# Cross attention's queries projected in the first output stage, and a new order of cross attention

## The chip, the cores and the metric

The program runs on one core of a Trainium2 chip. The metric is the time of one execution in microseconds, measured on the device; the kernel before takes 3669.41 us (median of 3 runs, 3668.03 to 3670.81).

The engines: PE is TensorE (matmuls and transposes), DVE VectorE, ACT ScalarE, POOL GpSimd, SP the engine that issues most of the DMAs here. PEld are TensorE's weight loads, which overlap its matmuls.

## The reference

One decoder layer with its norms behind the sums, over 32 batches of 100 tokens, width 512, all in float32:

```python
x = layernorm(x + self_attention(x))                     # 16 heads, 4 key/value groups, head size 128
q = rmsnorm(x @ Wq + bq, qn_w); k = rmsnorm(ctx @ Wk + bk, kn_w); v = ctx @ Wv + bv
scores = q @ k.T / sqrt(128) + mask                      # 361 context keys a batch
x = layernorm(x + softmax(scores) @ v @ Wo)              # cross attention
x = layernorm(x + experts(x))                            # the best 2 of 8 experts for each token
```

Here `rmsnorm(a, w)` is `a * rsqrt(mean(a * a) + 1e-6) * w` over each head's 128 values.

## The kernel before

The program is a row of stages, each a block of its own with a barrier between: `attention` for self attention, `output_and_norm` (output projection, residual, norm), `attention` again for cross attention, a second output projection that also routes, and the experts. Heads and normed tokens go through device memory between the stages.

Each float32 operand is split into a high part that TensorE takes in one pass (written by ACT) and a low remainder (written by DVE); `three_products` (lines 53 to 55) adds high x high, low x high and high x low. A 512-wide projection of one tile is thus 4 x 3 matmuls of 128x512.

`output_and_norm` works on 25 tiles of 128 tokens: 16 heads x 3 matmuls a tile into one of two accumulators (`acc`), then residual and norm on DVE and POOL while TensorE works on the next tile. Its weights come in four loads of 1 MB into four staging buffers.

`attention` in its cross form works on one batch of 100 tokens at a time. The stages of a batch have short names: `x` transposes the tokens, `ctx` the context (one tile of up to 128 keys each), `q0` to `q3`, `k0` to `k2`, `v0` to `v2` project, `sqq` and `sqk` make the norms (squares on ACT, the rest on POOL), `qT` and `kT` transpose q and k, `s` makes one group's scores (4 heads), `l` scales them, adds the mask and takes the maximum (DVE, two heads at a time), `e` is the exponential (ACT) and the division by the sum (POOL), `pT` transposes the probabilities (three tiles of keys), `pv` multiplies them with v, `o` stores. The digits are the group, the tile or the half; a prime marks work for the next batch. `CROSS_ORDER` lists them, and **every engine goes through the one list, doing its part of each stage**, with semaphores for what comes from other engines. So an instruction is late if its data is late, or if one ahead of it in its own engine's queue is.

PSUM has eight banks: two `work` banks shared in turn by the stages `x ctx q qT k kT v`, four for one group's scores, two for `pT` and `pv`. A `work` stage may begin on PE when DVE has finished with the `work` stage before the last (`work_free`, line 408). The scores of a head may be overwritten when `l` has read them (`s_free`). `pT_hi` and `pT_lo` have one buffer in cross attention, so ACT splits a group's `pT` only after the `pv` of the group before.

```python
WORK = ("x", "ctx", "q", "qT", "k", "kT", "v")
    BANKS = 2 if cross else 4
                    if kind in WORK:
                        wait(pe, work_free, at(WORK) - BANKS + 1)
                        ps = work[place % BANKS]
```

Of the kernel before, what the change touches and what calls it, by code (L numbers as in the profile page):

```python
# [19 lines left out]
F32 = mybir.dt.float32  # L20
# [153 lines left out]
def stages(text):  # L174
# [18 lines left out]
    pT00 pT01 s1 l10 q2 pT02 e10 l11 sqq2 q3 qT2 pv0 e11 qT3 sqq3 o0 s2 l20 ctx0' pT10 ctx1' pT11 e20 l21  # L193
    pT12 ctx2' x0' s3 e21 pv1 k0' o1 pT20 l30 pT21 k1' sqk0' e30 pT22 sqk1' l31 k2' q0' e31 sqk2' pv2 qT0'
    o2 q1' sqq0' pT30 kT0' pT31 kT2' pT32 sqq1' kT1' s0' qT1' pv3 l00' l01' o3 e00' v0' e01' v2' v1' kT3'
# [7 lines left out]
def attention(nc, ctx, tag, x, context, weights, biases, norm_weights, mask, heads_out, consts, sems):  # L203
# [11 lines left out]
    wq, wk, wv = weights  # L215
    GW = PER_GROUP * HEAD_DIM
    KV0 = HEADS * HEAD_DIM
# [11 lines left out]
    X_DONE = [("x", n) for n in range(X_PARTS)]  # L229
    PARTS = 2 if cross else 1  # L230
# [11 lines left out]
    p_sb = sbuf(nc, scope, f"{tag}_p", [P, 2, PER_GROUP, keys])  # L242
    x_raw = sbuf(nc, scope, f"{tag}_x_raw", [P, MODEL])
    x_hi = sbuf(nc, scope, f"{tag}_x_hi", [P, MODEL_TILES, SEQ], F32R)
    x_lo = sbuf(nc, scope, f"{tag}_x_lo", [P, MODEL_TILES, SEQ], F32R)
# [6 lines left out]
    if cross:  # L252
# [4 lines left out]
        bq_sb = sbuf(nc, scope, f"{tag}_bq", [P, HEADS * HEAD_DIM])  # L257
# [6 lines left out]
    q_tok = sbuf(nc, scope, f"{tag}_q_tok", [P, 2, GW])  # L264
# [8 lines left out]
    neg_max = sbuf(nc, scope, f"{tag}_neg_max", [P, 2, PER_GROUP])  # L273
    row_sum = sbuf(nc, scope, f"{tag}_row_sum", [P, 2, PER_GROUP])
    inv_sum = sbuf(nc, scope, f"{tag}_inv_sum", [P, 2, PER_GROUP])
# [20 lines left out]
    x_in = sem("x_in")  # L296
    c_in = [sem(f"c_in{t}") for t in range(KT if cross else 0)]
# [10 lines left out]
    by_rows = {"q": wq, "k": wk, "v": wv}  # L308
# [36 lines left out]
    with nc.Block() as block:  # L345

        @block.sync
        def _(sp):
            if cross:
                for n in range(2):  # L350
                    sp.dma_start(nw_sb[:, n:n + 1], norm_weights[n].rearrange("(p a) -> p a", a=1)).then_inc(small_in, 16)
                sp.dma_start(bk_sb[:, :], biases[1].partition_broadcast(P)).then_inc(small_in, 16)

            def load_later():

                sp.dma_start(bq_sb[:, :], biases[0].partition_broadcast(P)).then_inc(later_in, 16)
                sp.dma_start(mask_sb[0:SEQ, :], mask).then_inc(later_in, 16)
                sp.dma_start(bv_sb[:, :], biases[2].rearrange("(g p) -> p g", p=P),
                             allow_slow_non_contiguous=True).then_inc(later_in, 16)

            def load_batch(j):
                sp.dma_start(x_raw[0:SEQ, :], x[j]).then_inc(x_in, 16)
                if cross:
                    for t, (k0, kn) in enumerate(key_tiles):
                        sp.dma_start(c_raw[0:kn, t, :], context[j, k0:k0 + kn, :]).then_inc(c_in[t], 16)

            load_batch(0)
# [6 lines left out]
            for i, stages in order.runs(sp, kept=2):  # L374
                load = not isinstance(i, int) or i < BATCH - 2
                for kind, index, j, at, place in order.walk(i, stages):
# [3 lines left out]
                    if kind == "ctx" and load:  # L380
                        sp.wait_ge(work_full, at(WORK) + 1)
                        k0, kn = key_tiles[index]
                        sp.dma_start(c_raw[0:kn, index, :], context[j + 1, k0:k0 + kn, :]).then_inc(c_in[index], 16)
# [10 lines left out]
        def _(pe):  # L394
# [9 lines left out]
            for i, stages in order.runs(pe):  # L404
                for kind, index, j, at, place in order.walk(i, stages):
# [13 lines left out]
                    elif kind == "ctx":  # L419
                        pe.wait_ge(c_in[index], 16 * (j + 1))  # L420
                        kn = key_tiles[index][1]
                        for t in range(MODEL_TILES):
                            last = pe.transpose(ps[:, t * kn:(t + 1) * kn], c_raw[0:kn, index, t * P:(t + 1) * P],
# [5 lines left out]
                    elif kind in ("k", "v"):  # L429
                        k0, kn = key_tiles[index]  # L430

                        pe.wait_ge(work_free, order.upto(WORK, [("ctx", index)] if cross else X_DONE, j))
# [14 lines left out]
                    elif kind == "s":  # L447
                        g, n = index, unit(j, index)

                        pe.wait_ge(work_free, order.upto(WORK, [("qT", g), ("kT", g)], j))  # L450
# [9 lines left out]
                    elif kind == "pT":  # L460
# [8 lines left out]
                        for h in range(PER_GROUP):  # L469
                            last = pe.transpose(turn[t % 2][0:kn, h * SEQ:(h + 1) * SEQ],  # L470
                                                p_sb[0:SEQ, g % 2, h, k0:k0 + kn], ident[0:SEQ, 0:SEQ])
# [15 lines left out]
        def split_place(kind, index):  # L487
# [4 lines left out]
            if kind == "ctx":  # L492
                k0, kn = key_tiles[index]
                return c_hi[:, :, k0:k0 + kn], c_lo[:, :, k0:k0 + kn], MODEL_TILES * kn, MODEL_TILES, P
# [19 lines left out]
        def _(act):  # L514
# [7 lines left out]
            for i, stages in order.runs(act):  # L522
                for kind, index, j, at, place in order.walk(i, stages):
# [19 lines left out]
                    elif kind == "e":  # L543
# [9 lines left out]
                        for h in part_heads(part):  # L553
                            if cross:
                                last = act.activation(p_sb[0:SEQ, g % 2, h, :], p_sb[0:SEQ, g % 2, h, :], ACT.Exp,  # L555
                                                      bias=neg_max[0:SEQ, g % 2, h:h + 1],
                                                      accum_out=row_sum[0:SEQ, g % 2, h:h + 1])
                            else:
                                last = act.activation(p_sb[0:SEQ, g % 2, h, :], head_scores(g, h, keys), ACT.Exp,  # L559
                                                      scale=norms[0:SEQ, g, h:h + 1],  # L560
                                                      accum_out=row_sum[0:SEQ, g % 2, h:h + 1])
# [9 lines left out]
                    elif kind == "o":  # L571
# [4 lines left out]
                        if cross and isinstance(j, int) and j == 0:  # L576
                            act.wait_ge(later_in, 48)
# [7 lines left out]
        def _(dve):  # L585
# [21 lines left out]
            for i, stages in order.runs(dve):  # L607
                for kind, index, j, at, place in order.walk(i, stages):
# [13 lines left out]
                    elif kind in ("q", "k"):  # L622
# [7 lines left out]
                        if cross:  # L630
                            if isinstance(j, int) and j == 0 and kind == "q":
                                dve.wait_ge(later_in, 48)
# [1094 lines left out]
```

## Time and profile before

| | |
|---|---|
| median of 3 runs | 3669.41 us |
| the profiled execution | 3670.52 us, its span 3668.8 us |
| granted TensorE clock, mean | 0.97 |
| PE busy | 3409.0 us (93%) |
| DVE, ACT, POOL busy | 1940.2, 1950.0, 1651.1 us |
| ACT, high part of a 512-wide v tile | 0.597 us each |
| DVE, low part of a 512-wide v tile; add of the bias to q | 0.692; 0.689 us each |
| DVE, low part of a pT tile; of kT | 0.569; 0.588 us each |
| ACT, high part of kT | 0.559 us each |
| heads of cross attention stored, 200 KB in runs of 400 bytes | 2.5 us from issue to landing |
| a 512 KB piece of self attention's weights | 3.7 us from issue to landing |
| a 1 MB load of heads in the first output stage | 6.2 us from issue to landing |

### The profile page before, as it was taken

The page shows a single profiled execution, that of the slowest core. Times are in us where ns is not written, and L with a number is a line of the kernel's source. Part 1 is how long each engine was busy: PE and PEld are TensorE (multiplying, and loading weights), DVE is VectorE, ACT ScalarE, POOL GpSimd, SP SyncE. Part 2 cuts the span into 40 slices and gives each one's busy share as a digit, 9 for nine tenths or more (in the row PEclk, how much of TensorE's full clock was granted, in tenths as well). Part 3 has the DMA queues.
Part 4 walks back from the last instruction along what each step waited for, and adds up shares of the span by engine and source line. Part 5 has one row for each costly group of instructions (what it writes and reads, how often), then busy time and mean ns, then how long its engine had stood idle before and what let it go on. Part 6 is the DMA issues. An engine that isn't in the chain of part 4 may idle for free. (4 is left out here: it accounts for less than half of the span.)

```text
span 3668.8 us, 67308 instructions
## 1 busy us (share of the span) xinstructions
PE 3409.0 (93%) x19203; PEld 2818.9 (77%) x19203; DVE 1940.2 (53%) x3575; ACT 1950.0 (53%) x7141; POOL 1651.1 (45%) x2063
## 2 busy tenths in 40 slices
PE   8999999999899699999999999999999889978990
PEld 6777777777688588888888888888888768857880
DVE  4333333333443466666666666666666644435446
ACT  6666666666211366656665666566656521214442
POOL 3555555455000155555555555555555525442441
PEclk9999999999899899999999999999999989989995
DMA  3111111111554311101110111011101054435337
GB/s 96 34 38 38 36 37 37 38 34 34 179 151 141 117 38 37 36 26 37 35 36 26 38 34 36 26 38 34 36 26 38 16 172 125 122 91 161 123 120 297
DMA packets 333952, 258.13 MB, mean 70 GB/s; under 512 B 150425, under 2 KB 275584, under 8 KB 333742
## 3 DMA queue, kind: packets, MB, share of 16 engines
q1 hardware_dynamic: 315886, 214.02, 20.1%
q0 software_dynamic: 10784, 29.95, 2.5%
q10 hardware_dynamic: 7200, 13.11, 1.0%
q8 instruction: 46, 0.75, 0.1%
q14 instruction: 36, 0.29, 0.0%
HBM read 169.87 MB, written 87.16 MB: 70 GB/s over the span
## 5 line engine op out<-in xcount | busy, mean ns | idle before, releaser
L689 POOL TENSOR_TENSOR cross_inv_sum<-cross_row_sum,neg_one 100x2 f32<-100x2 f32 x256 | 178.2, 696 | 533.1 <-ACT cross_p L555 533.1
L555 ACT ACTIVATE cross_p<-cross_p,cross_neg_max 100x361 f32<-100x361 f32 x512 | 300.9, 591 | 127.0 <-DVE cross_neg_max L651 127.0
L692 POOL TENSOR_TENSOR cross_p<-cross_p,cross_inv_sum 100x722 f32<-100x722 f32 x256 | 356.1, 1391 | 20.0
L569 ACT ACTIVATE cross_pT_hi<-cross_turn 128x400 fp32r<-128x400 f32 (+1 forms) x384 | 185.6, 502 | 253.1 <-PE cross_turn L470 252.6
L53 PE MATMUL cross_work<-cross_w_hi,cross_c_hi 128*128 128x512 f32 (+1 forms) x768 | 309.7, 403 | 11.0 <-DVE cross_v_lo L621 7.2
L53 PE MATMUL self_work<-self_w_hi,self_x_hi 128*100 128x512 f32 x768 | 312.3, 407 | 8.1 <-ACT self_w_hi L518 6.0
L55 PE MATMUL self_work<-self_w_hi,self_x_lo 128*100 128x512 f32 x768 | 304.7, 397 | 0.0
L54 PE MATMUL self_work<-self_w_lo,self_x_hi 128*100 128x512 f32 x768 | 304.4, 396 | 0.0
L55 PE MATMUL cross_work<-cross_w_hi,cross_c_lo 128*128 128x512 f32 (+1 forms) x768 | 303.9, 396 | 0.0
L54 PE MATMUL cross_work<-cross_w_lo,cross_c_hi 128*128 128x512 f32 (+1 forms) x768 | 303.2, 395 | 0.0
L647 DVE SCALAR_TENSOR_TENSOR cross_p<-cross_scores,cross_norms,cross_mask 100x361 f32<-100x361 f32 x512 | 278.0, 585 | 0.0
L659 DVE TENSOR_TENSOR cross_pT_lo<-cross_turn,cross_pT_hi 128x400 fp32r<-128x400 f32 (+1 forms) x384 | 215.5, 569 | 45.6 <-ACT cross_pT_hi L569 38.9
L651 DVE TENSOR_REDUCE cross_neg_max<-cross_p 100x2 f32<-100x722 f32 x256 | 231.8, 905 | 8.9
L675 POOL TENSOR_TENSOR cross_norms<-cross_means,neg_half 100x4 f32<-100x4 f32 (+2 forms) x224 | 225.5, 1007 | 23.4 <-POOL cross_means L670 10.4
L470 PE MATMUL cross_turn<-ident,cross_p 100*128 100x100 f32 (+1 forms) x1536 | 194.8, 256 | 33.5 <-DVE cross_pT_lo L659 27.4
L470 PEld LDWEIGHTS cross_turn<-ident,cross_p 100*128 100x128 f32 (+1 forms) x1536 | 165.1, 151 | 71.0 <-DVE cross_pT_lo L659 34.3
L689 POOL TENSOR_TENSOR self_inv_sum<-self_row_sum,neg_one 100x4 f32<-100x4 f32 x128 | 128.8, 1007 | 195.1 <-ACT self_p L559 195.1
L659 DVE TENSOR_TENSOR self_pT_lo<-self_turn,self_pT_hi 100x400 fp32r<-100x400 f32 x128 | 73.3, 573 | 261.0 <-ACT self_pT_hi L569 261.0
L53 PE MATMUL cross_work<-cross_w_hi,cross_x_hi 128*100 128x512 f32 x512 | 205.8, 402 | 0.0
L55 PE MATMUL cross_work<-cross_w_hi,cross_x_lo 128*100 128x512 f32 x512 | 201.7, 394 | 0.0
L54 PE MATMUL cross_work<-cross_w_lo,cross_x_hi 128*100 128x512 f32 x512 | 199.6, 390 | 0.0
L559 ACT ACTIVATE self_p<-self_scores,self_norms 100x100 f32<-100x100 f32 x512 | 167.9, 340 | 46.4 <-PE self_scores L55 24.2
(268 smaller groups left out, 10077.3 us busy)
## 6 DMA issues: line engine op xcount, KB each, us to landing
heads<-self_o SPq DMA_DIRECT2D x128, 200.0 KB, 2.4
heads<-cross_o SPq DMA_DIRECT2D x128, 200.0 KB, 2.5
self_out_h_raw<-heads SPq DMA_DIRECT2D x24, 1024.0 KB, 6.2
cross_out_h_raw<-heads SPq DMA_DIRECT2D x24, 1024.0 KB, 6.4
cross_c_raw<-in_ctx SPq DMA_DIRECT2D x64, 256.0 KB, 3.2
experts_picked<-answers SPq DMA_DIRECT2D x25, 512.0 KB, 7.8
cross_c_raw<-in_ctx SPq DMA_DIRECT2D x32, 210.0 KB, 2.8
self_x_raw<-in_x SPq DMA_DIRECT2D x32, 200.0 KB
```

The lines of the kernel that those rows point to most:

```text
L53: pe.matmul(out, sh, mh, start=first, stop=False)
L54: pe.matmul(out, sh, ml, start=False, stop=False)
L55: return pe.matmul(out, sl, mh, start=False, stop=last)
L470: last = pe.transpose(turn[t % 2][0:kn, h * SEQ:(h + 1) * SEQ], p_sb[0:SEQ, g % 2, h, k0:k0 + kn], ident[0:SEQ, 0:SEQ])
L555: last = act.activation(p_sb[0:SEQ, g % 2, h, :], p_sb[0:SEQ, g % 2, h, :], ACT.Exp, bias=neg_max[0:SEQ, g % 2, h:h + 1], accum_out=row_su ...
L569: act.activation(pT_hi[0:kn, g % NBUF, t, :], turn[t % 2][0:kn, 0:PER_GROUP * SEQ], ACT.Copy).then_inc(pT_hi_ready, 1)
L647: dve.scalar_tensor_tensor(p_sb[0:SEQ, g % 2, h, :], head_scores(g, h, keys), norms[0:SEQ, g, h:h + 1], mask_sb[0:SEQ, :], ALU.mult, ALU.a ...
L651: dve.tensor_reduce(neg_max[0:SEQ, g % 2, heads.start:heads.stop], p_sb[0:SEQ, g % 2, heads.start:heads.stop, :], AX, ALU.max, negate=True ...
L659: dve.tensor_tensor(pT_lo[0:kn, g % NBUF, t, :], turn[t % 2][0:kn, 0:PER_GROUP * SEQ], f32(pT_hi[0:kn, g % NBUF, t, :]), ALU.subtract).the ...
L675: pool.tensor_tensor(norms[0:rows, slot, :], means[0:rows, slot, :], neg_half[0:rows, 0:4], ALU.pow).then_inc(norm_ready, 1)
L689: pool.tensor_tensor(inv_sum[0:SEQ, g % 2, here], row_sum[0:SEQ, g % 2, here], neg_one[0:SEQ, 0:len(heads)], ALU.pow).then_inc(inv_ready, 1)
L692: pool.tensor_tensor(p_sb[0:SEQ, g % 2, here, :], p_sb[0:SEQ, g % 2, here, :], inv_sum[0:SEQ, g % 2, here].unsqueeze(2).to_broadcast([SEQ, ...
```

## The change

The query projection of cross attention moves into the stage before it. `output_and_norm` becomes `output_norm_and_query`: behind each tile's norm it transposes the 128 normed tokens, projects all 16 heads, adds the bias, takes the norms, transposes q and stores q's high and low part and the norms in device memory. The output projection of the next tile stands between. The stage is written out for all 25 tiles without a loop, its weights come in 16 pieces of 512 KB through two staging buffers, heads in quarters with one buffer.

Cross attention loses `x`, `q`, `sqq` and `qT`. It loads q of a group (`Q`, on SP) when the same group's scores of the batch before have been read; `s` waits for that load. `ctx` now makes one tile of 128 features over all 361 keys, four a batch instead of three by keys. The probabilities have four buffers instead of two, and the order is new:

```diff
 CROSS_ORDER = """
-    pT00 pT01 s1 l10 q2 pT02 e10 l11 sqq2 q3 qT2 pv0 e11 qT3 sqq3 o0 s2 l20 ctx0' pT10 ctx1' pT11 e20 l21
...
+    pT00 pT01 l11 ctx0' ctx1' e11 ctx2' ctx3' pT02 pv0 o0 Q0' Q1' k0' pT10 pT11 s2 sqk0' l20 pT12 e20 l21 pv1 e21 o1
+    s3 l30 k1' e30 l31 pT20 pT21 e31 k2' Q2' Q3' pT22 sqk1' pv2 o2 pT30 pT31 sqk2' pT32 pv3 o3 v0' kT0' kT1' kT2' kT3'
+    s0' l00' e00' l01' v1' e01' s1' l10' e10' v2'
 """
+    P_BUFS = GROUPS if cross else 2
+            def load_queries(j, g):
+                wait(sp, s_free, PER_GROUP * (unit(j - 1, g) + 1))
+                heads, tokens = slice(g * PER_GROUP, (g + 1) * PER_GROUP), bass.ds(j * SEQ, SEQ)
+                for kept, tile in zip(queries, (f32(q_hi[:, g, :]), f32(q_lo[:, g, :]))):
+                    sp.dma_start(tile.rearrange("p (h s) -> p h s", h=PER_GROUP), kept[:, heads, tokens]
+                                 ).then_inc(q_in[g], 16)
+                sp.dma_start(q_norms[0:SEQ, g, :], queries[2][tokens, heads]).then_inc(q_in[g], 16)
...
+                            pe.wait_ge(work_free, order.upto(WORK, [("kT", g)], j))
+                            pe.wait_ge(q_in[g], 48 * (j + 1))
...
-                k0, kn = key_tiles[index]
-                return c_hi[:, :, k0:k0 + kn], c_lo[:, :, k0:k0 + kn], MODEL_TILES * kn, MODEL_TILES, P
+                return c_hi[:, index, :], c_lo[:, index, :], keys, None, P
```

The new stage, cut to the order of its work (`project` is the output projection, `turn_tile` the transposes of the normed tokens, `turn_q` those of q; ACT and DVE follow with the parts of the same names):

```diff
+            def load_part(k):
+                if k >= W_SLOTS:
+                    sp.wait_ge(w_lo_ready, k - W_SLOTS + 1)
+                sp.dma_start(stage[:, k % W_SLOTS, :, :], parts[k][0]).then_inc(w_in[k % W_SLOTS], 16)
...
+            for n in range(TILES):
+                if n + 2 < TILES:
+                    for c in range(CHUNKS):
+                        load_heads(n + 2, c)
+                    load_res(n + 2)
+                for g in range(GROUPS):
+                    store_q(n, g)
...
+            for k in range(O_PARTS, len(parts)):
+                split_part(k)
+                if 2 <= k - O_PARTS < 2 + CHUNKS:
+                    split_heads(1, k - O_PARTS - 2)
+            for n in range(TILES):
+                store(n)
+                split_x(n)
+                for g in range(GROUPS):
+                    square_q(n, g)
+                    if g >= 1:
+                        split_q(n, g - 1)
+                    if n + 2 < TILES:
+                        split_heads(n + 2, g)
+                split_q(n, GROUPS - 1)
...
+            def turn_q(n, g):
+                u = n * GROUPS + g
+                pe.wait_ge(q_ready, u + 1)
+                wait(pe, qT_ready, u - 1)
...
+            project(0, 0, HEADS)
+            for n in range(TILES):
+                if n + 1 < TILES:
+                    project(n + 1, 0, 2 * CHUNK)
+                turn_tile(n)
+                if n + 1 < TILES:
+                    project(n + 1, 2 * CHUNK, HEADS)
+                for g in range(GROUPS):
+                    query(n, g)
+                    if g >= 1:
+                        turn_q(n, g - 1)
+                turn_q(n, GROUPS - 1)
```

What the new order does to the queues is seen at three places. The first is PE in cross attention's loop where the context is transposed (`cross_c_raw`), before, with the probabilities' transposes (`cross_p`) and those of x (`cross_x_raw`):

```order
L423 MATMUL cross_work<-ident,cross_c_raw 128x128 x4
L470 MATMUL cross_turn<-ident,cross_p 128x100 x4
L423 MATMUL cross_work<-ident,cross_c_raw 128x128 x4
L470 MATMUL cross_turn<-ident,cross_p 128x100 x4
L470 MATMUL cross_turn<-ident,cross_p 105x100 x4
L423 MATMUL cross_work<-ident,cross_c_raw 128x105 x4
L416 MATMUL cross_work<-ident,cross_x_raw 128x100 x4
```

and the same place on PE in the changed kernel:

```order
L488 MATMUL cross_turn<-ident,cross_p 128x100 x8
L437 MATMUL cross_work<-ident,cross_c_raw 128x128 x2
L437 MATMUL cross_work<-ident,cross_c_raw 128x105
L437 MATMUL cross_work<-ident,cross_c_raw 128x128 x2
L437 MATMUL cross_work<-ident,cross_c_raw 128x105
L437 MATMUL cross_work<-ident,cross_c_raw 128x128 x2
L437 MATMUL cross_work<-ident,cross_c_raw 128x105
L437 MATMUL cross_work<-ident,cross_c_raw 128x128 x2
L437 MATMUL cross_work<-ident,cross_c_raw 128x105
L488 MATMUL cross_turn<-ident,cross_p 105x100 x4
```

Three context tiles stood between other transposes; now four follow one another, each in the next of the two `work` banks.

The second is DVE at that place in the changed kernel, from the split of `v2` (`cross_v_lo`) over those of `pT00` and `pT01` (`cross_pT_lo`), `l11` (`cross_p`, `cross_neg_max`) and the context (`cross_c_lo`) to the bias of `k0` (`cross_k_tok`):

```order
L638 TENSOR_TENSOR cross_v_lo<-cross_work,cross_v_hi 105x512
L675 TENSOR_TENSOR cross_pT_lo<-cross_turn,cross_pT_hi 128x400 x2
L663 SCALAR_TENSOR_TENSOR cross_p<-cross_scores,cross_q_norms,cross_mask 100x361 x2
L667 TENSOR_REDUCE cross_neg_max<-cross_p 100x2
L638 TENSOR_TENSOR cross_c_lo<-cross_work,cross_c_hi 128x361 x4
L675 TENSOR_TENSOR cross_pT_lo<-cross_turn,cross_pT_hi 105x400
L648 TENSOR_TENSOR cross_k_tok<-cross_work,cross_bk 128x512
```

The half `l11` stands ahead of all four context tiles.

The third is PE where k is transposed (`cross_k_tok`), before:

```order
L470 MATMUL cross_turn<-ident,cross_p 128x100 x4
L444 MATMUL cross_work<-ident,cross_k_tok 128x128 x2
L444 MATMUL cross_work<-ident,cross_k_tok 128x105
L470 MATMUL cross_turn<-ident,cross_p 128x100 x4
L444 MATMUL cross_work<-ident,cross_k_tok 128x128 x2
L444 MATMUL cross_work<-ident,cross_k_tok 128x105
L470 MATMUL cross_turn<-ident,cross_p 105x100 x4
L444 MATMUL cross_work<-ident,cross_k_tok 128x128 x2
L444 MATMUL cross_work<-ident,cross_k_tok 128x105
```

and now, behind the last product of `v0` and ahead of the scores `s0`:

```order
L55 MATMUL cross_work<-cross_w_hi,cross_c_lo 128x512
L458 MATMUL cross_work<-ident,cross_k_tok 128x128 x2
L458 MATMUL cross_work<-ident,cross_k_tok 128x105
L458 MATMUL cross_work<-ident,cross_k_tok 128x128 x2
L458 MATMUL cross_work<-ident,cross_k_tok 128x105
L458 MATMUL cross_work<-ident,cross_k_tok 128x128 x2
L458 MATMUL cross_work<-ident,cross_k_tok 128x105
L458 MATMUL cross_work<-ident,cross_k_tok 128x128 x2
L458 MATMUL cross_work<-ident,cross_k_tok 128x105
L53 MATMUL cross_scores<-cross_k_hi,cross_q_hi 100x362
```

The four `kT` were spread among other work; now they stand in a row between `v0` and `s0`.

## Rows read from the trace of the kernel before

In the stretches the columns are the stretch, its length, the busy time of PE, PEld, DVE, ACT and POOL with the number of instructions, the granted clock, the DMA share and GB/s. In the views in time order a row is the start, the duration, engine, line, operation, output and input, and the count of instructions in a run.

**Rows 1.** Busy time: output stage, cross start, loop, last batch (stretch us, length, busy (instructions))

```profile
927.00:1219.70 292.70, 274.92 (x1200) 226.73 (x1200) 117.36 (x132) 55.91 (x32) 18.25 (x50) 0.97 0.49 149
1219.70:1277.00 57.30, 35.53 (x139) 27.25 (x140) 29.89 (x49) 27.51 (x83) 15.52 (x17) 0.74 0.56 169
1277.00:2900.50 1623.50, 1598.37 (x9178) 1355.16 (x9177) 1075.71 (x1798) 1019.78 (x3689) 864.59 (x1023) 1.00 0.12 33
2900.50:2941.00 40.50, 29.07 (x158) 24.93 (x156) 21.51 (x36) 19.17 (x60) 14.81 (x16) 0.83 0.06 16
```

**Rows 2.** PE in time order, x transposes of batches 1 and 31 (start us, us)

```profile
1294.13 0.51 PE L416 MATMUL cross_work<-ident,cross_x_raw 100*128 100x100 f32 x4
...
2865.01 0.51 PE L416 MATMUL cross_work<-ident,cross_x_raw 100*128 100x100 f32 x4
```

**Rows 3.** PE in time order, one batch of the loop

```profile
1883.43 0.40 PE L53 MATMUL cross_work<-cross_w_hi,cross_x_hi 128*100 128x512 f32 x1
...
1886.21 0.35 PE L53 MATMUL cross_turn<-cross_pT_hi,cross_v_hi 128*128 128x400 f32 x1
...
1887.85 0.51 PE L438 MATMUL cross_work<-ident,cross_q_tok 100*128 100x100 f32 x4
...
1905.87 0.47 PE L444 MATMUL cross_work<-ident,cross_k_tok 128*128 128x128 f32 x3
1906.18 0.85 PE L470 MATMUL cross_turn<-ident,cross_p 100*128 100x100 f32 x8
1906.81 0.39 PE L53 MATMUL cross_scores<-cross_k_hi,cross_q_hi 128*100 128x362 f32 x1
...
1908.86 0.39 PE L53 MATMUL cross_work<-cross_w_hi,cross_x_hi 128*100 128x512 f32 x1
```

**Rows 4.** DVE in time order, the same batch

```profile
1892.54 0.58 DVE L618 SCALAR_TENSOR_TENSOR cross_k_lo<-cross_work,cross_kw,cross_k_hi 128x361 fp32r<-128x361 f32 x1
1893.04 0.56 DVE L659 TENSOR_TENSOR cross_pT_lo<-cross_turn,cross_pT_hi 128x400 fp32r<-128x400 f32 x1
...
1897.12 1.09 DVE L647 SCALAR_TENSOR_TENSOR cross_p<-cross_scores,cross_norms,cross_mask 100x361 f32<-100x361 f32 x2
...
1899.06 1.08 DVE L647 SCALAR_TENSOR_TENSOR cross_p<-cross_scores,cross_norms,cross_mask 100x361 f32<-100x361 f32 x2
```

**Rows 5.** ACT in time order, the same batch

```profile
1893.33 0.50 ACT L569 ACTIVATE cross_pT_hi<-cross_turn 105x400 fp32r<-105x400 f32 x1
1893.73 0.30 ACT L540 ACTIVATE cross_square<-cross_q_tok 100x128 f32<-100x128 f32 x1
...
1894.90 0.55 ACT L531 ACTIVATE cross_k_hi<-cross_work,cross_kw 128x361 fp32r<-128x361 f32 x1
...
1912.60 0.59 ACT L555 ACTIVATE cross_p<-cross_p,cross_neg_max 100x361 f32<-100x361 f32 x1
1913.76 0.29 ACT L540 ACTIVATE cross_square<-cross_q_tok 100x128 f32<-100x128 f32 x1
```

**Rows 6.** POOL in time order, the same batch

```profile
1883.94 0.20 POOL L670 TENSOR_TENSOR cross_means<-cross_sums,qk_eps 128x4 f32<-128x4 f32 x1
...
1886.31 0.70 POOL L689 TENSOR_TENSOR cross_inv_sum<-cross_row_sum,neg_one 100x2 f32<-100x2 f32 x1
...
1888.43 0.20 POOL L670 TENSOR_TENSOR cross_means<-cross_sums,qk_eps 105x4 f32<-105x4 f32 x1
```

**Rows 7.** Groups of splits of self attention's weight pieces (count: ns min/median/max, starts)

```profile
L518 ACT ACTIVATE self_w_hi<-self_w_stage x12: 1038/1056/1122, 7.7 to 39.2; 128x1024 fp32r<-128x1024 f32 x12
...
L602 DVE TENSOR_TENSOR self_w_lo<-self_w_stage,self_w_hi x12: 1212/1226/2062, 8.8 to 40.5; 128x1024 fp32r<-128x1024 f32 x12
```

**Rows 8.** Busy time of short stretches around the clock's falls

```profile
1252.80:1255.00 2.20, 0.29 (x4) 0.07 (x2) 2.20 (x5) 1.75 (x10) 0.74 (x2) 1.00 0.58 172
1256.20:1259.40 3.20, 3.20 (x15) 3.01 (x14) 1.11 (x2) 1.50 (x9) 1.20 (x2) 0.56 0.39 114
3324.00:3328.00 4.00, 1.97 (x16) 1.73 (x16) 3.02 (x6) 2.45 (x5) 0.00 (x0) 1.00 1.09 286
```

More of the change, by code:

```diff
@@ L229, in attention @@
     X_DONE = [("x", n) for n in range(X_PARTS)]
+    C_DONE = [("ctx", m) for m in range(MODEL_TILES)]
     PARTS = 2 if cross else 1
@@ L630, in _ @@
                         if cross:
-                            if isinstance(j, int) and j == 0 and kind == "q":
-                                dve.wait_ge(later_in, 48)
-                            bias = bq_sb[0:rows, index * GW:(index + 1) * GW] if kind == "q" else bk_sb[0:rows, :]
-                            dve.tensor_tensor(dst, work[place % BANKS][0:rows, :], bias, ALU.add).then_inc(work_free, 1)
+                            dve.tensor_tensor(dst, work[place % BANKS][0:rows, :], bk_sb[0:rows, :],
+                                              ALU.add).then_inc(work_free, 1)
                         else:
@@ L785, in store @@
-            def store(n, b):
-                act.wait_ge(normed_ready, n + 1)
-                act.dma_start(out[bass.ds(n * P, P), :], normed[:, b, :]).then_inc(stored[b], 16)
-            for n, b, j in tiles(act):
-                if not isinstance(n, int) or n > 0:
-                    act.wait_ge(h_in[b], j * 16 + 16)
-                    wait(act, acc_full, n - 1)
-                    act.activation(h_hi[:, b, :, :], h_raw[:, b, :, :], ACT.Copy).then_inc(hi_ready, 1)
-                if not isinstance(n, int) or n > 1:
-                    store(n - 2, b)
@@ new lines, in _ @@
+            for k in range(O_PARTS, len(parts)):
+                split_part(k)
+                if 2 <= k - O_PARTS < 2 + CHUNKS:
[10 more added lines that the diff above has]
+                split_q(n, GROUPS - 1)
@@ new lines, in _ @@
+            for kind, k in split_order():
+                if kind == "h":
+                    split_heads(0, k)
+                else:
+                    split_part(k)
+            for k in range(O_PARTS, len(parts)):
+                split_part(k)
+                if 2 <= k - O_PARTS < 2 + CHUNKS:
+                    split_heads(1, k - O_PARTS - 2)
+                if k - O_PARTS == 3:
+                    sum_up(0)
+                if k - O_PARTS == 5:
+                    normalise(0)
+            dve.wait_ge(bias_in, 16)
@@ new lines, in _ @@
+            for n in range(TILES):
+                split_x(n)
+                for g in range(GROUPS):
+                    keep_q(n, g)
+                    if g >= 1:
+                        split_q(n, g - 1)
+                    if n + 2 < TILES:
+                        split_heads(n + 2, g)
+                    if n + 1 < TILES and g == 0:
+                        sum_up(n + 1)
+                    if n + 1 < TILES and g == 1:
+                        normalise(n + 1)
+                split_q(n, GROUPS - 1)
@@ L857, in _, with invert @@
         @block.gpsimd
         def _(pool):
-            for n, b, j in tiles(pool):
+            def invert(n):
                 pool.wait_ge(norm.moments_ready, n + 1)
@@ L1695, in decoder @@
         sems = []
-        wq, wk, wv, wo = cross_w
-        attention(nc, ctx, "cross", by_batch(x1), context, (wq, wk, wv), cross_b, cross_norm, mask, heads[1], consts, sems)
+        attention(nc, ctx, "cross", None, queries, context, (cross_wk, cross_wv), cross_b[1:], cross_norm, mask,
+                  heads[1], consts, sems)
         routing = Routing(nc, ctx)
```

405 lines of the change are left out of this document (269 added, 136 removed).

## The prediction

> **What bounds the kernel now.** I read the stretches by stage first, then the engines' rows in order of time inside one batch of cross attention. The stretches [rows 1] are to be read for TensorE's busy time against their length: in the first output projection it is busy for 274.9 of 292.7 us, in cross attention's loop for 1598 of 1623.5 us at the full clock (2.4 GHz), while no other engine passes 1076 us. Both stages are TensorE's. The x transposes of batch 1 and of batch 31 start 1570.9 us apart, 30 batches, so a batch takes 52.4 us [rows 2]; TensorE idles for some 0.8 of it. What counts is the time from one start to the next, not the listed duration, as matmuls overlap: twelve products of a 128x512 tile take 2.78 us, a pv 1.64, four transposes 0.31, a group's scores 2.05 [rows 3].
>
> **What leaves cross attention.** Per batch 48 query products (4 x 2.78), 16 query transposes (4 x 0.31) and the 4 of x (0.3) go: 12.7 us of TensorE. Its own work left is 52.4 - 0.8 - 12.7 = 38.9 us. The evictions, squares and norms of q leave VectorE, ScalarE and GpSimd. If TensorE stayed as full as now, the loop would give back 31 x 12.5 = 388 us.
>
> **What the first output stage gains.** 25 tiles of 128 tokens instead of 32 of 100: per tile 48 query products at 0.2275 us (274.9 us over 1200 products less the ramp, [rows 1]) = 10.9, four times four 128-wide query transposes and four of x at about 0.44 (three of them take 0.31, [rows 3]) = 2.2, and one wait: the last group's transposes stand right behind its product, so they wait for VectorE's bias add, 0.69 + 0.15 = 0.85. Together 14.0 us, over 25 tiles 349 us. ScalarE gets some 9 us a tile (16 squares at 0.29 [rows 5], splits of 0.5), VectorE 10, GpSimd 6; all lie beside TensorE's 24.9 and cost nothing unless TensorE gets short. The stores of q and the loads of heads are 3.5 MB a tile, 140 GB/s, no more than the 149 of the same stretch now [rows 1]; the loads of a tile are issued one tile ahead, so SP waiting for a q part delays nobody that is due.
> The start grows. Sixteen weight parts of 512 KB go through two slots; one passes in about 3.9 (load, as the same size takes in self attention, 3.7) + 1.06 + 1.23 [rows 7] + 0.5 to issue = 6.7, two at a time 3.35, so 54 us; with the first heads (2.9) and the split of x behind the last part, the first query product stands at about 60 us from the stage's first DMA. Only two output projections (22 us) can run in that time, and before the change the same point in work lay at 25 + 11 = 36. So +24. The end (q's last split and store, 4 KB of norms) is 3 longer. Sum: 349 + 24 + 3 = +376 us; bounds +340 (start hidden, transposes at 0.31 each) and +400 (parts at 4 us, stores late by 0.5 a tile).
>
> **What the new order does to a batch.** TensorE, VectorE, ScalarE and GpSimd follow one list. Two work banks are left, so each context, key or value tile waits until VectorE is done with the tile before the last. I follow the rows' times along the new list; 0 is the start of the transposes pT31. A hop between engines is 0.05, a product's last result 0.2 behind its slot.
> 1. ScalarE: two splits (0.40 each [rows 5]), then the squares of k2 (1.17) ahead of pT32's split, 0.5; VectorE 0.57: at 3.3 the last third of pv3 (0.55) and v0 (2.78): 6.65.
> 2. The four kT stand together now. kT1 waits for v0's eviction (0.2 + 0.60 + 0.69 and hops, 8.25), kT3 for kT1's (0.5 + 0.56 + 0.59 and hops, 10.05); behind it s0 at 10.35. 1.2 of work in 3.7.
> 3. s0, v1, s1, v2 run without a gap: 20.0.
> 4. Behind v2 stand ScalarE 0.60 and VectorE 0.61, then pT00, pT01 (0.49 each [rows 4]) and l11, 1.94 [rows 4], ahead of the context tiles' splits: l11 ends at 24.4. Its exponentials (1.16) stand ahead of ctx2, ctx3 and pT02 on ScalarE (0.45 + 0.45 + 0.5): 27.1; VectorE 0.57; the last third of pv0 ends at 28.3. TensorE has 3.8 of work in these 8.3.
> 5. k0 alone (2.78): 31.1, VectorE idle meanwhile. pT10, pT11, their splits, l20 (1.94), then pT12's split: pv1 ends at 36.2, with s2 inside.
> 6. s3 and k1: 41.0.
> 7. l31 stands behind k1's bias add: 41.85 + 2.0; exponentials 1.26, GpSimd's half 2.17 [rows 6]: pT30 at 47.45, next pT31 at 47.75.
> The same addition over the old list gives 50.2 where rows show 51.6 of work, so half of the batch, TensorE's own part, is 2.8% short: 48.2. Now the clock. After 2.2 us in which TensorE did next to nothing (0.29 busy) the granted clock went to its lower level (1.2 GHz) and stood there for most of 3.2 us [rows 8]; in a stretch of the experts' stage, bursts of transposes that fill 1.97 of 4 us, it stayed up [rows 8]. Step 4 has a pause of 2.9 us between ctx1 and ctx2, so I expect one fall a batch; step 2's pauses are 1.1 and 0.75 us, so rarely one there. One fall at pv0 and k0 costs at most half of 3.2; I take 1.5. A batch is then 49.7 us, 2.7 less than now.
> The Trainium skill, "TensorE: Matmul & The Clock Gate", section "A second HAM failure mode: psum-queue depth-cycling", says that a loop which cycles through PSUM banks and pauses briefly between its groups can swing between the two clocks, and loses at each swing. The trace shows no such swing in the loop now (1.00 over 1623.5 us). By the rule both thin places of every batch fall: that is the rival of the falling clock below.
> The ends: before the loop cross attention spends 57.3 us [rows 1], now with 8 weight chunks instead of 24 and no q: about 44; the last batch, without q2 and q3, some 31 for 40.5 [rows 1]. So cross attention goes from 1723 to 44 + 31 x 49.7 + 31 + 3 (leaving it, as now) = 1619: -105. The query loads (two of 200 KB and 1.6 KB a group) are issued 28 us or more ahead of their scores, against 2.5 us to land for heads' stores of the same 400-byte runs: nothing, and at five times that still nothing. Behind the scores' new wait for them all of TensorE's list would stand, behind SP's wait for l31 only the stores of o2 and o3. Four buffers for p instead of two end a wait of l for pT that no row shows: nothing.
>
> **Sum.** 3670.5 (the profiled execution; span 3668.8, the rest outside it) + 376 - 105 = 3942, and 1 less for the median of 3669.4: 3940 us.
>
> **Rivals.**
> - TensorE stays full: some of my waits are absent and the list hides the rest. For it: the old list, as tightly packed, idles 0.8 a batch, and VectorE (29 us), ScalarE (25) and GpSimd (24) have room in 38.9. Against it: steps 2 and 4 need no guess beyond the bank rule and a queue's order. At 39.9 a batch: 3670 + 376 - 409 = 3637, faster. It decides from a batch under 41 us.
> - Half of the waits: 44 a batch, 31 x 5.7 = 177 less than mine: 3765. For it: hops and evictions may overlap more than I let them.
> - The clock falls in both thin places of every batch: 53 a batch, 3940 + 102 = 4045. For it: [rows 8]; against it: step 2's pauses are the shorter kind.
> - The queries come late, SP's list standing behind o's store and l31: 3 us a batch more, 4040. Against it: the 28 us of cover.
> That queries are not moved as said can't be; the products stand in the new stage.
>
> **Chances.** Forecast 0.58 (its own range 3850 to 4030), TensorE full 0.10, half of the waits 0.14, falling clock 0.13, late queries 0.05. The range that leaves out two in ten: 3755 to 4060. Faster by over 0.2% (what a measurement here can tell from no change) 0.10, within it 0.02, slower 0.88.
>
> **What will show it.** Right: the first output stage 660 to 680 us from its first DMA to cross attention's, with TensorE waiting at its start for weight splits; a batch of 48 to 51 us between two ctx0; TensorE waiting for VectorE's c_lo before ctx2, for v_lo and k_lo among the four kT, for pT_lo ahead of pv; a granted clock under 1.00 in the loop, with slices at 0.5 before k0. Wrong: a loop with TensorE over 95% busy, a wait of scores for q's DMA, or an output stage whose tile takes more than 26 us.

## The result, and the profile after

The changed kernel takes 4103.46 us (median of 4 runs, 4100.75 to 4106.67) against 3670.11 for the kernel before it (4 runs, 3668.03 to 3671.11): a ratio of 1.118, with a 95% interval of 1.116 to 1.120. I had forecast 3940 and a range of 3755 to 4060. The direction and the cause in cross attention came out; the first output stage is 140 us longer than I worked out, and that puts the time outside the range.

The stretches of the profiled execution (span 4104.9 us), with the columns of [rows 1]: the first output stage, cross attention's start, 30 turns of its loop, its last batch.

```profile
928.90:1737.60 808.70, 682.08 (x2900) 547.99 (x2900) 277.50 (x441) 260.92 (x1041) 140.68 (x250) 0.88 0.41 126
1737.60:1782.20 44.60, 29.07 (x128) 23.45 (x129) 18.87 (x33) 17.74 (x55) 11.48 (x14) 0.75 0.49 127
1782.20:3294.30 1512.10, 1308.49 (x6842) 1092.91 (x6841) 893.06 (x1500) 801.06 (x2491) 699.98 (x751) 0.94 0.26 64
3344.70:3379.80 35.10, 23.03 (x108) 19.57 (x106) 17.03 (x28) 14.55 (x37) 12.39 (x12) 0.73 0.09 24
```

| | forecast | measured |
|---|---|---|
| first output stage, from its first DMA to cross attention's | 669 us | 808.7 |
| its first query product after the first DMA | 60 | 59.4 |
| one of its tiles | 24.9 | 30.71 |
| cross attention, from its first DMA to the next stage's | 1619 | 1642.2 |
| its start; its last batch with the way out | 44; 34 | 44.6; 35.1 |
| a batch in the loop | 49.7 | 50.4 (1512.1 / 30) |

The kernel before had the granted clock at 1.00 over its loop and TensorE busy for 98% of it [rows 1]. Now the loop has 0.94 and TensorE is busy for 1308.5 of 1512.1 us: 6.8 us idle in each batch where there were 0.8. The longest waits of PE in the two stages (who waited, for whom, us in total, times, longest):

```profile
PE cross_work L437 <- DVE cross_c_lo L638: 87.9, 32, 2.8
PE self_out_qT L960 <- DVE self_out_q_tok L1018: 83.7, 48, 3.1
PE cross_work L458 <- DVE cross_v_lo L638: 34.2, 31, 1.1
PE cross_turn L488 <- DVE cross_pT_lo L675: 26.1, 34, 1.3
PE cross_work L458 <- DVE cross_k_lo L635: 25.2, 32, 1.0
```

Four of the five are cross attention's. Those for `cross_c_lo`, `cross_v_lo` and `cross_k_lo` were forecast where they are; the one for `cross_pT_lo` I had put ahead of `pv`, and most of it stands ahead of the transposes `pT32`. The second line is the output stage's transposes of q, and there I had counted on one short wait.

**The tile of the output stage.** PE in time order, from a tile's last query product over the transposes of q of groups 2 and 3 to the next output projection and the next tile's transposes:

```profile
1305.86 0.39 PE L55 MATMUL self_out_q<-self_out_wq_hi,self_out_x_lo 128*128 128x512 f32 x1
1306.78 0.66 PE L960 MATMUL self_out_qT<-ident,self_out_q_tok 128*128 128x128 f32 x4 [0.54 <-DVE self_out_q_tok L1018]
1310.50 1.12 PE L960 MATMUL self_out_qT<-ident,self_out_q_tok 128*128 128x128 f32 x4 [3.06 <-DVE self_out_q_tok L1018]
1311.27 0.78 PE L53 MATMUL self_out_acc<-self_out_w_hi,self_out_h_hi 128*128 128x512 f32 x1
...
1316.04 0.40 PE L55 MATMUL self_out_acc<-self_out_w_hi,self_out_h_lo 128*128 128x512 f32 x1
...
1319.01 0.60 PE L940 MATMUL self_out_turn<-ident,self_out_normed 128*128 128x128 f32 x4
```

By the starts TensorE stands still from 1306.09 (the last product's slot of 0.23 us) to 1306.78 and, with 0.35 us of transposes between, from 1307.13 to 1310.50: 4.1 us. Then eleven products take 4.77 us from 1311.27 to 1316.04 where at full clock they take 2.5, and the transposes ahead of them 0.77 for 0.35: 2.7 us more. Here are the two stretches, the pause and what follows it:

```profile
1307.20:1310.50 3.30, 0.24 (x3) 0.00 (x1) 1.89 (x3) 1.86 (x9) 1.21 (x2) 0.79 0.27 86
1310.50:1316.00 5.50, 5.50 (x15) 4.53 (x16) 1.89 (x3) 2.81 (x11) 1.21 (x2) 0.51 0.70 219
```

The granted clock fell during the pause and stood at its lower level (0.51 of full in the mean) for the 5.5 us behind it. What TensorE waited for is VectorE's bias add of group 3. VectorE in time order, and below it ScalarE:

```profile
1306.04 0.69 DVE L1018 TENSOR_TENSOR self_out_q_tok<-self_out_q,self_out_bq 128x512 f32<-128x512 f32 x1
1308.55 0.69 DVE L1024 TENSOR_TENSOR self_out_qT_lo<-self_out_qT,self_out_qT_hi 128x512 fp32r<-128x512 f32 x1 [1.83 <-ACT self_out_qT_hi L894]
1309.16 0.68 DVE L981 TENSOR_TENSOR self_out_h_lo<-self_out_h_raw,self_out_h_hi 128x512 fp32r<-128x512 f32 x1
1309.76 0.68 DVE L1018 TENSOR_TENSOR self_out_q_tok<-self_out_q,self_out_bq 128x512 f32<-128x512 f32 x1
```

```profile
1306.76 0.31 ACT L885 ACTIVATE self_out_square<-self_out_q_tok 128x128 f32<-128x128 f32 x1 [1.89 <-DVE self_out_q_tok L1018]
...
1307.65 0.29 ACT L885 ACTIVATE self_out_square<-self_out_q_tok 128x128 f32<-128x128 f32 x1
1307.85 0.19 ACT L885 ACTIVATION_READ_ACCUMULATOR self_out_square<-self_out_q_tok 128x1 f32 x1
1307.95 0.57 ACT L894 ACTIVATE self_out_qT_hi<-self_out_qT 128x512 fp32r<-128x512 f32 x1
```

This is a chain through two queues. The products of group 3 were done at 1306.1, but in VectorE's list the add of group 3 (1309.76) stands behind the low part of group 1's turned q (1308.55). That waits for ScalarE's high part (1307.95), which in ScalarE's list stands behind the four squares of group 2 (from 1306.76), and these need the add of group 2 (1306.04). VectorE was idle for 1.83 us of it. No engine is short of time; each follows a list in which something unready stands ahead of something ready.

**The loop of cross attention.** PE over the transposes of context, and over those of keys, in one batch:

```profile
1932.18 0.85 PE L488 MATMUL cross_turn<-ident,cross_p 100*128 100x100 f32 x8
1932.87 0.48 PE L437 MATMUL cross_work<-ident,cross_c_raw 128*128 128x128 f32 x3
1933.76 0.53 PE L437 MATMUL cross_work<-ident,cross_c_raw 128*128 128x128 f32 x3 [0.41 <-DVE cross_v_lo L638]
1937.11 1.44 PE L437 MATMUL cross_work<-ident,cross_c_raw 128*128 128x128 f32 x6 [2.81 <-DVE cross_c_lo L638]
...
1968.11 0.47 PE L458 MATMUL cross_work<-ident,cross_k_tok 128*128 128x128 f32 x3
1969.69 1.03 PE L458 MATMUL cross_work<-ident,cross_k_tok 128*128 128x128 f32 x6 [1.10 <-DVE cross_v_lo L638]
1971.50 0.86 PE L458 MATMUL cross_work<-ident,cross_k_tok 128*128 128x128 f32 x3 [0.78 <-DVE cross_k_lo L635]
```

I had worked out a pause of 2.9 us ahead of `ctx2`; it is 2.81. I had 1.1 and 0.75 among the keys; they are 1.10 and 0.78. No wait of TensorE for a load of q is in the trace.

The granted clock fell in the same two places, behind the context tiles in all 30 batches of the stretch and behind the keys in 23. In the batch that follows, from the end of its context tiles and from its scores `s0`:

```profile
1987.70:1992.20 4.50, 4.41 (x19) 4.26 (x20) 2.12 (x5) 2.23 (x7) 2.09 (x2) 0.62 0.38 124
2022.60:2026.10 3.50, 3.50 (x14) 3.33 (x13) 2.48 (x5) 0.56 (x1) 0.00 (x0) 0.53 0.00 0
```

### The profile page after: what moved, and what is told of

Read it like the earlier page. It is cut to its first block and busy times, and to the rows that moved or that the text cites. A ratio compares the mean times of both kernels' runs of the same rounds, so it can differ in the third digit from the quotient of the medians.

```text
span 4104.9 us, 66204 instructions
## 1 busy us (share of the span) xinstructions
PE 3558.1 (87%) x18727; PEld 2903.4 (71%) x18727; DVE 1932.3 (47%) x3612; ACT 1949.3 (47%) x6982; POOL 1625.2 (40%) x2007
## 5 line engine op out<-in xcount | busy, mean ns | idle before, releaser
L885 ACT ACTIVATE self_out_square<-self_out_q_tok 128x128 f32<-128x128 f32 x400 | 118.8, 298 | 357.3 <-DVE self_out_q_tok L1018 357.3
L663 DVE SCALAR_TENSOR_TENSOR cross_p<-cross_scores,cross_q_norms,cross_mask 100x361 f32<-100x361 f32 x512 | 279.9, 585 | 2.2 <-PE cross_scores L55 0.2
L1071 POOL TENSOR_TENSOR self_out_means<-self_out_sums,qk_eps 128x4 f32<-128x4 f32 x100 | 19.9, 199 | 570.3 <-ACT self_out_square L885 570.3
L53 PE MATMUL self_out_acc<-self_out_w_hi,self_out_h_hi 128*128 128x512 f32 x400 | 186.3, 466 | 30.5 <-DVE self_out_w_lo L986 17.8
L53 PE MATMUL cross_turn<-cross_pT_hi,cross_v_hi 128*128 128x400 f32 (+1 forms) x384 | 170.8, 445 | 19.3 <-DVE cross_pT_lo L675 14.6
```

The source lines that it names most:

```text
L53: pe.matmul(out, sh, mh, start=first, stop=False)
L663: dve.scalar_tensor_tensor(p_sb[0:SEQ, g % P_BUFS, h, :], head_scores(g, h, keys), q_norms[0:SEQ, g, h:h + 1], mask_sb[0:SEQ, :], ALU.mult ...
```

## The experiments

Theory W, for the output stage: the 5.8 us a tile are a wait in two queues and a fall of the clock behind it. Its rival L: the stage is slower by itself, from its load or its traffic. Theory U, for cross attention: without the queries, the softmax's chain lies uncovered, and an order is worth what it covers. Its rivals: the new order alone is at fault (N), or the two banks and the one buffer bound the batch whatever the order (B). Each time below is of one execution unless more are named; the four of the changed kernel lie within 6 us.

### The wait filled

```diff
+    spare = psum(nc, scope, f"{tag}_spare", [P, GW])
...
+                for _ in range(12):
+                    pe.matmul(spare[:, :], wq_hi[:, 0, 0, 0:P], wq_hi[:, 0, 1, :], start=True, stop=True)
                 turn_q(n, GROUPS - 1)
```

> Twelve products of 128x512 into a PSUM bank that nobody reads stand ahead of the last group's transposes of q in every tile of the first output stage, where TensorE idles 3.4 us by its starts (one tile is 30.7 us). Nothing else differs, and what they compute is not used. Theory W (a wait in VectorE's and ScalarE's queues, and a fall of the clock behind it): the wait ends when it did, the products fill it (12 x 0.23 = 2.7 us), the clock stays at 2.4 GHz and the 2.7 us lost to it per tile come back: tile 28.0, kernel 4103 - 24 x 2.7 = about 4040. Rival L (the clock falls from the stage's load, or transposes and products are slower there by themselves): nothing comes back, tile 30.7, kernel 4103. Third: the wait is none, the products only add: tile 33.4, kernel 4170.

Measured: 4045.16 us (the kernel before beside it: 3667.55), a tile of 28.18. The wait of PE there, as above:

```profile
PE self_out_qT L961 <- DVE self_out_q_tok L1021: 19.5, 46, 0.5
```

300 products of work more make the kernel 58 us faster. What the clock costs in a tile is the 2.5 us by which the tile shrank; the wait itself is still there, with products in it. L falls.

### The transposes later

```diff
                     project(n + 1, 0, 2 * CHUNK)
+                if n >= 1:
+                    turn_q(n - 1, GROUPS - 1)
                 turn_tile(n)
...
-                turn_q(n, GROUPS - 1)
+            turn_q(TILES - 1, GROUPS - 1)
```

> On TensorE alone the last group's transposes of q are issued half an output projection later (behind the first 24 products of the tile after the next, 5.5 us). No other engine's list changes. Theory W: wait and fall of the clock both go; 0.8 us remain ahead of the third group's transposes: tile 24.5, kernel 4103 - 24 x 6.2 = about 3954. Rival L: only what is a wait goes, the clock's 2.7 us stay: tile 27.2, kernel 4020; and if the wait is bound by memory traffic instead of the queues, it comes back ahead of the projection: tile 30.7, 4103.

Measured: 3969.77 us, a tile of 24.86, and the granted clock between 1100 and 1400 us at 1.00:

```profile
1100.00:1400.00 300.00, 293.64 (x1401) 240.81 (x1400) 124.38 (x206) 118.20 (x496) 68.11 (x122) 1.00 0.49 148
```

```profile
PE self_out_qT L960 <- DVE self_out_q_tok L1020: 13.1, 25, 0.6
```

The long wait and the fall both go with one move on one engine, and no wait for memory comes in their place. The third group's wait stays, 0.5 us a tile.

### The queues in another order

On ScalarE, then VectorE, then GpSimd:

```diff
-                    square_q(n, g)
                     if g >= 1:
                         split_q(n, g - 1)
+                    square_q(n, g)
```

```diff
                 split_x(n)
+                if n + 1 < TILES:
+                    sum_up(n + 1)
                 for g in range(GROUPS):
                     keep_q(n, g)
+                    if n + 1 < TILES and g == 0:
+                        normalise(n + 1)
...
-                    if n + 1 < TILES and g == 0:
-                        sum_up(n + 1)
-                    if n + 1 < TILES and g == 1:
-                        normalise(n + 1)
```

```diff
-                norms_of(n, 0)
                 if n + 1 < TILES:
                     invert(n + 1)
-                for g in range(1, GROUPS):
+                for g in range(GROUPS):
```

> TensorE's list is left as it is. ScalarE splits the turned q of a group ahead of the next group's squares instead of behind them; VectorE adds residual and output (with its statistics) at the tile's start instead of behind the first group; GpSimd inverts the deviation first. Theory W: VectorE reaches the last group's bias add in time, and what remains is the product's own wait, some 1.0 us for which I had written 0.85, too short for a fall of the clock: tile 24.7, kernel 4103 - 24 x 6.0 = about 3959. Rival L: tile 30.7 or, with the clock's share kept, 28: 4040 to 4103.

Measured: 3968.29 us, a tile of 25.05, and this wait:

```profile
PE self_out_qT L960 <- DVE self_out_q_tok L1018: 16.3, 25, 0.7
```

One wait a tile, of 0.7 us: the wait that I had forecast (0.85), in a tile that I had put at 24.9. With TensorE's list untouched, the lists of the other three made all the difference; which of the three moves was needed for it was not measured apart.

### Both (o_best)

> Both changes together: TensorE's last transposes half a projection later, and the new order on ScalarE, VectorE and GpSimd. Theory W: no wait is left in a tile, 96 products at 0.2275 us and 20 transposes in five runs of 0.35 make 23.6 to 23.7: kernel 4103 - 24 x 7.0 = about 3935, and the output stage some 640 us from its first DMA to cross attention's. Rival L: 27 or more a tile, 4015 or more. Rival D (with TensorE full, the stores of q and loads of heads, 3.5 MB a tile, are the next bound): 25 us a tile or more, with waits on DMAs, 3966 or more.

Measured: 3941.66 us, a tile of 24.14. TensorE in the stretch of its tiles:

```profile
1000.00:1551.90 551.90, 551.55 (x2657) 457.49 (x2655) 240.39 (x387) 229.25 (x936) 126.93 (x228) 1.00 0.49 151
```

Busy for 551.55 of 551.9 us at the full clock. The tile is 0.5 longer than W had it. By the starts the first product behind a run of transposes takes 0.32 us instead of 0.23, and where two runs touch, the second starts 0.44 after the first; so each of the five runs costs 0.44, as the prediction had it, and not 0.35. Rival D's sign, a wait for a DMA, is absent. That the whole lands at 3940, my forecast for the changed kernel, is luck: it comes of a tile 0.8 us shorter than my 24.9 and a batch 0.7 us longer than my 49.7.

### The old order without the queries

```diff
 CROSS_ORDER = """
...
+    pT00 pT01 s1 l10 Q0' pT02 e10 l11 Q1' pv0 e11 o0 s2 l20 ctx0' pT10 ctx1' pT11 e20 l21 Q2' pT12 ctx2' ctx3' s3 e21
+    pv1 k0' o1 pT20 l30 pT21 k1' sqk0' e30 pT22 sqk1' l31 k2' Q3' e31 sqk2' pv2 o2 pT30 kT0' pT31 kT2' pT32 kT1' s0'
+    pv3 l00' l01' o3 e00' v0' e01' v2' v1' kT3'
```

> The changed kernel, with the order of cross attention's stages put back to that of the kernel before: what was x, q, sqq and qT is left out of the old list, the fourth context tile stands behind the third, the loads of q go where the scores of their group have been read. First output stage as in the changed kernel. Theory U (uncovered waits: the queries were what stood in the old list's gaps; without them the softmax's chain over VectorE, ScalarE and GpSimd shows in any order that follows it closely): a batch of 47.8 to 48.9 us by the addition along this list, against 50.4 measured for the new one: 4103 - 31 x 1.5 to 2.6 = 4022 to 4057. Rival N (the new order alone is at fault, its runs of context and key transposes): the old spacing leaves TensorE as full as it was, 0.8 us idle a batch, 39.7 a batch, 4103 - 31 x 10.7 = 3771.

Measured: 4169.04 us (3671.21 beside it), 52.4 us a batch. N falls: the old spacing is worse than the new order by 2 us a batch. U forecast that TensorE would not be full, and it is not; but I had 47.8 to 48.9, faster than the changed kernel, and this one is slower by 66 us. The waits of the context and of the keys for VectorE are gone, and these stand in their place:

```profile
PE cross_turn L488 <- POOL cross_p L708: 187.1, 64, 4.2
...
PE cross_work L458 <- POOL cross_k_tok L696: 50.7, 32, 4.7
```

The first comes twice a batch, 2.9 us each in the mean, for GpSimd's division of the probabilities: TensorE waits for the end of the softmax's chain. The second is the keys' transposes, 1.6 us a batch, for GpSimd's part in the norm of k. The loop's granted clock is lower than in the changed kernel (0.89 for 0.94):

```profile
1839.10:3305.90 1466.80, 1223.39 (x6387) 1072.08 (x6386) 832.17 (x1401) 738.92 (x2326) 651.61 (x701) 0.89 0.24 61
```

More falls of the clock than the addition had put in are a likely reason for the 3.5 to 4.6 us that it missed. An estimate: a mean clock of 0.89 is 11.5 us a batch at the lower level, 0.94 is 6.0, and if 6.0 cost 1.9 us (measured in the next section), 11.5 cost 3.6. That is argued and not shown; no run of this order without the falls was made.

### The thin places filled

```diff
+                    if cross and kind == "ctx" and index == 2 and not (isinstance(i, int) and i < 0):
+                        dense(9)
+                    if cross and kind == "kT" and index in (1, 3) and not (isinstance(i, int) and i < 0):
+                        dense(4)
```

Here `dense(n)` is n products of 128x512 into `scores[:, 0, :]`.

> The changed kernel with products of 128x512 that nobody reads (into a scores bank that is free there) in the two thin places of each batch: nine ahead of the third context tile, four each ahead of the second and the fourth transposed key tile. Theory C (the pauses there make the clock fall, twice in most batches): the waits end when they did, the clock stays at 2.4 GHz, and what the falls cost goes: by the addition without falls 47.2 to 48.2 a batch for 50.4, 4103 - 31 x 2.2 to 3.2 = 4004 to 4035. Rival L (the clock is lowered by the load of the loop, or the slow products there have another cause): nothing goes, 4103; and where the products only stand in the way of the transposes, up to 4103 + 31 x 1 = 4134.

Measured: 4041.51 us, 48.5 us a batch (29 batches in 1405.8 us), and the clock at 0.99:

```profile
1825.50:3231.30 1405.80, 1312.75 (x7108) 1073.52 (x7107) 858.36 (x1450) 769.50 (x2409) 675.74 (x726) 0.99 0.27 66
```

The clock's falls cost 1.9 us a batch. What is left, 48.2 in most batches (in seven of 30 a fall remains, and they take 49.3), is the sum that my walk along the list gave without them.

### New orders for cross attention

Both stand on the output stage of o_best. The first:

```diff
 CROSS_ORDER = """
...
+    e21 ctx0' pv0 Q0' o0 pT10 Q3' ctx1' Q1' pT11 ctx2' pT12 ctx3' pv1 l31 pT20 e30 o1 e31 k2' pT21 sqk2' k0' k1' sqk0'
+    Q2' pT22 pv2 sqk1' o2 pT30 pT31 pT32 kT0' kT1' pv3 e00' s0' l00' l01' v0' kT2' l10' l11' s1' e01' v1' kT3' e10'
+    l20' pT00' e11' o3 l21' s2' v2' pT01' pT02' l30' s3' e20'
```

> The output stage of o_best (24.0 us a tile) and an order of cross attention that I searched for with an addition along the queues, with durations and hops of the changed kernel's trace: context tiles one by one among transposes of the probabilities, scores of all four groups a batch ahead, keys' transposes apart. Theory U: what is lost is waits that the order leaves uncovered, so an order with room between each chain's links gets nearly all of it back: 40.1 us a batch by the addition, 40 to 42 with a margin of 0.25 for each of some eight small waits: o_best's 3942 - 31 x 8.4 to 10.4 = 3620 to 3682, on either side of the kernel before (3668). Rival B (two work banks and one buffer of transposed probabilities bound the batch whatever the order): 45 or more, 3775 or more.

Measured: 3654.95 us (3671.21 beside it), 41.0 us a batch. B falls. PE's loop, 30 turns of it, and the transposes of context in two batches:

```profile
1632.40:2861.40 1229.00, 1190.39 (x6842) 1025.96 (x6841) 887.68 (x1501) 775.08 (x2492) 697.24 (x750) 1.00 0.32 78
```

```profile
1632.39 0.47 PE L437 MATMUL cross_work<-ident,cross_c_raw 128*128 128x128 f32 x3
1634.72 0.48 PE L437 MATMUL cross_work<-ident,cross_c_raw 128*128 128x128 f32 x3
1635.68 0.47 PE L437 MATMUL cross_work<-ident,cross_c_raw 128*128 128x128 f32 x3
1636.73 0.47 PE L437 MATMUL cross_work<-ident,cross_c_raw 128*128 128x128 f32 x3
...
1673.19 0.47 PE L437 MATMUL cross_work<-ident,cross_c_raw 128*128 128x128 f32 x3
```

The four context tiles, with other work between, wait for nobody. TensorE is busy for 97% of the loop at the full clock, 1.3 us idle a batch, with the same banks and buffers.

The second, from the same search, starts `ctx0' pT02 ctx1' pv0 e20 ctx2' ctx3' o0 pT10 l30 s3 k0'` and ends `s2' pT00' l21' v2' pT01'`.

> As best_b, with another order from the same search (all four context tiles near the batch's start, the last scores not ahead): 40.25 us a batch by the addition, and the same rest: 3942 - 31 x 8.4 to 10.2 = 3626 to 3682. Rival B: 3775 or more. If this and best_b come out over 2 us a batch apart, the addition lacks a link that one of the two rests on.

Measured: 3673.64 us (3671.21 beside it), 41.6 a batch, 0.6 from the first: within what was expected, and no gain on the kernel before.

The first once more, in five executions against nine of the kernel before:

> best_b once more, timed in five rounds against the kernel before: one look gave 3655 for 3671 beside it. If that was no accident, a ratio of 0.995 to 0.997 with an interval that leaves out 1. Theory U then stands with the whole change made to pay; if the interval holds 1, moving the queries has only been brought back to nothing.

Measured: 3655.03 us against 3670.32, a ratio of 0.9953 with an interval of 0.9940 to 0.9967. So the move, with an order made for it, can be made to pay, by 15 us. No order was sought for the kernel before; its loop idles 0.8 us a batch, 25 us in all, so whether it could gain as much with the queries left where they were stays open.

## Why the prediction missed, point by point

- **The output stage's tile: wrong, and the miss is here.** The step that failed is "one wait: the last group's transposes stand right behind its product, so they wait for VectorE's bias add, 0.69 + 0.15 = 0.85", with its neighbour "all lie beside TensorE's 24.9 and cost nothing". I added up what each engine has to do in a tile and did not walk along the lists, as I did for cross attention. The wait was 4.1 us by the starts, and 2.7 us of lower clock came behind it, which [rows 8] would have told. 24 x 5.8 = 139 of the 163 us by which I was short. The run with the other queues has the 0.85 (measured 0.7 idle, a tile of 25.05), so the sum held for lists that the kernel does not have. The bound of +400 held no wait for a queue either, and none of the rivals stood in this stage; a tile of more than 26 us was among my signs of being wrong, and it came.
- **The start and the end of the stage: right.** 59.4 us for 60.
- **The waits in cross attention: right.** The pauses ahead of `ctx2`, and of `kT1` and `kT3`, came within 0.1 us, and the walk's 48.2 a batch was met when the thin places were filled (48.2 in most batches). The 2.8% that the walk added for TensorE's half of the batch is 0.7 of 47.75 and makes 48.4, where I wrote 48.2; the difference is 6 us in the whole. The rival with half of the waits found nothing to stand on.
- **The clock in cross attention: half right.** I put one fall in a batch, at `pv0` and `k0`, for 1.5 us, and "rarely one" at the keys. There were two in 23 of the 30 batches from 1783 to 3294 us: `s0` takes 2.95 to 3.4 us from its first start to its last in these, and 1.86 in the other seven. Together they cost 1.9 us a batch where I had 1.5, which is 0.4 of the 0.7 us between 50.4 and 49.7; the rest was not traced to one step. The rival of the falling clock had the mechanism nearly right and the price too high (53 a batch).
- The Trainium skill, "TensorE: Matmul & The Clock Gate", section "A second HAM failure mode: psum-queue depth-cycling", has a loop that pauses briefly between its groups swing between the two clocks, and pay at each swing. As I applied it, the clock falls at both thin places in every batch. The trace agrees at the context in all 30 batches and at the keys in 23; the price, by the filled run, is 1.9 us a batch.
- **The rival "TensorE stays full": wrong for this order, and right as a possibility.** 41.0 us a batch is where I had put the break-even, and the kernel that reaches it also needs the tile of 24.1 us to come out ahead, by 0.5%.
- **Late queries, four buffers: right.** TensorE has no wait for the loads of q, as forecast.

Where the 12.7 us a batch went that the queries took: 2.0 came back (52.4 to 50.4). Of the rest, 6.0 is idle time of TensorE that was not there before (6.8 for 0.8), 1.9 the lower clock by the filled run; the remaining 2.8 were not measured apart (a matmul is listed 0.16 us beyond its slot, and each pause shows one such end as busy).

## What to carry to other kernels

When work is taken out of a tightly packed loop, ask first what it was covering: here the queries' products stood where the softmax's chain and the evictions now leave gaps, and without them neither the old nor the new order kept TensorE full until one was made for what was left. Walk along the lists of all engines for every stage that is written anew, above all where a step that waits stands ahead of one that is ready; the sum of busy times says nothing about it. A pause on TensorE costs itself and the slow products behind it, so a pause of 3.4 us in a tile was worth almost 6, and moving one instruction group by half a projection can take both away.

## What the runs showed of the hardware that I had not expected

- More work can be faster: 300 products that nobody reads, in a wait, took 58 us off the kernel, and 17 a batch in the loop took off another 62 in its own run.
- The same pauses did not always make the clock fall. One batch with pauses of 1.10 and 0.78 us among the keys' transposes ran on at full clock, the next, above, at the lower one:

```profile
1918.90 0.47 PE L458 MATMUL cross_work<-ident,cross_k_tok 128*128 128x128 f32 x3
1920.47 1.03 PE L458 MATMUL cross_work<-ident,cross_k_tok 128*128 128x128 f32 x6 [1.10 <-DVE cross_v_lo L638]
1922.29 0.53 PE L458 MATMUL cross_work<-ident,cross_k_tok 128*128 128x128 f32 x3 [0.78 <-DVE cross_k_lo L635]
```

  The last three transposes are listed with 0.53 us here and with 0.86 there. The steps between the starts of the keys' transposes are the same to 0.01 us in all 30 batches. What decides between the two was not settled.
